# Recurrent block with post-LN and a gated FFN: 465 products of four column tiles written as one product of 128 columns

## The chip, the cores and the metric

The kernel runs on one core of one Trainium2 chip. The time is device microseconds of that core, the median of several executions; a profile of one more execution gives the rows below.

## The reference

A state-space recurrence over 512 steps for 8 sequences, each state 128 wide, then a projection, a layer norm, a gated FFN (128 to 384 and back) and a second layer norm, all in float32. Cut to what matters:

```python
u  = einsum('bsd,nd->bsn', x, Wi) + bi
sp = einsum('bsd,nd->bsn', x, Ws) + bs
def step(state, inp):                       # 512 times, one after another
    u_t, sp_t = inp
    state = tanh(state @ A.T + u_t @ B.T) + sp_t
    return state, state @ C.T
out = einsum('bsn,dn->bsd', ys, Wo) + bo
x = layernorm(x + out)
gate, up = x @ wg.T, x @ wu.T               # wg, wu, wd: integer weights / 127
x = layernorm(x + (silu(gate) * up) @ wd.T)
```

## The kernel before

The sequence is cut into 32 blocks of 16 steps. A block has 16 x 8 = 128 columns (step and batch). The input is kept transposed, 128 features by 4096 columns. The recurrence is kept as h = tanh(z): what depends on x alone is put into PSUM for a whole block ahead (`pre_even`, `pre_odd`, alternately), and each step adds `A_T` times the h of the step before to its own 8 columns.

TensorE's program is an order written out by hand, `period(k, parity)` (L388): 16 slots, one for each step of the chain. In each slot `chain_step` (L317) waits for the h of the step before (`h_ready`), multiplies `A_T` with its 8 columns, and signals `z_ready`; ScalarE's `chain_tanh` (L274, activation at L276) waits for that, writes h and signals `h_ready`. Behind the chain's product each slot has one product that is not in the chain, two in slot 8:

- slot 0 `mix_h`: block k-1's h times the output weights, the last term of the mix that the first layer norm reads (`mix_even`, `mix_odd`)
- slots 1 to 4 `residual` and `down` for block k-2 (`down_ps`)
- slots 5, 7, 13 `pre_x`, `pre_prev_x`, `pre_bias` for block k+1
- slot 6 `turn_x1`: block k-1's normed rows transposed by a product with the identity
- slots 8 (two), 9 `gate`; slots 10 to 12 `up`, for block k-1 (`gate_ps`, `up_ps`)
- slots 14, 15 `mix_bias`, `mix_x` for block k

Every product goes through `mm` (L309), which writes it as four column tiles: 32 output partitions each, the same 128 contraction rows and the same moving operand, the semaphore on the last. A float32 product of one tile is two weight loads and two matmuls on the chip, so a product of four tiles is 8 loads (LDWEIGHTS, engine PEld) and 8 matmuls (MATMUL, engine PE) in the profile. All share line L313. `keep_warm` (L336) multiplies constants in bfloat16 so that TensorE does not idle in the early slots; `mm_part` (L339) does some of the four tiles.

VectorE has the layer norms (`norm1`, `norm2`, with a Newton iteration for the root), the copy of the transposed rows (`copy_x1T`, L656), and the products of the gate (`gated_tiles` L663, `hidden_tiles` L669). ScalarE also has the gate's tanh (L281), in slots 10 to 12 behind the chain's. GpSimd copies x block by block (L239). The program of TensorE is block 0 written out (L440), period 1 without `down`, period 2, a loop over the periods 3 to 30, then the last block and the tail written out.

Of the kernel before, what the change touches and what calls it, by code (L numbers as in the profile page):

```python
# [25 lines left out]
BATCH, SEQ, D, HIDDEN = 8, 512, 128, 384  # L26
STEPS = 16
BLK = STEPS * BATCH
NBLK = SEQ // STEPS
HT = HIDDEN // D  # L30
# [17 lines left out]
def post_ln_recurrent_block(nc, x_t, w_chain, w_out, bo_row, w_gate_up, w_down, out):  # L48
# [5 lines left out]
    with ctx:  # L54
        def sb(name, shape, dt=fp32):
            return ctx.enter_context(nc.sbuf_tensor(name, shape, dt))

        def bank(name):
            return ctx.enter_context(nc.psum_tensor(name, [128, 512], fp32))
# [14 lines left out]
        wgu = sb("wgu", [D, 2 * HIDDEN])  # L74
        wd = sb("wd", [D, HT * D])
        prev_x_T = sb("prev_x_T", [D, 2 * D])
        AWs_T, BWi_T = prev_x_T[:, 0:D], prev_x_T[:, D:2 * D]
        WoC_T = sb("WoC_T", [D, D])
        mix_x_T = sb("mix_x_T", [D, D])
        z_col = sb("z_col", [D, 1])  # L80
        z_wide = sb("z_wide", [D, BLK])

        bi_head, bs_head = (c.to_broadcast([D, HEAD - BATCH]) for c in (bi_col, bs_col))
        out_bias = sb("out_bias", [D, D])
# [3 lines left out]
        row0 = sb("row0", [128, BLK])  # L88
        ident = sb("ident", [128, 128])
        x_blk = sb("x_blk", [D, 2, BATCH + BLK])  # L90
        h = sb("h", [D, 2, BLK])
        x1 = sb("x1", [BLK, 2, D])
        x1_T = sb("x1_T", [D, BLK])
        th = sb("th", [D, HT, BLK])
        gt = sb("gt", [D, HT, BLK])
        hid = sb("hid", [D, HT, BLK])
# [17 lines left out]
        pre = [bank("pre_even"), bank("pre_odd")]  # L114

        mix_bank = [bank("mix_even"), bank("mix_odd")]
        gate_ps, up_ps, down_ps = (bank(n) for n in ("gate_ps", "up_ps", "down_ps"))
# [4 lines left out]
        def mix(parity):  # L122
            return mix_bank[parity][:, 0:D]

        def x1T(parity):
            return mix_bank[parity][:, D:D + BLK]

        def z(k, i, parity):

            at = i * BATCH  # L130
            if isinstance(k, int) and k == 0 and i == 0:
                return mix_bank[0][:, 0:BATCH]
            if isinstance(k, int) and k == 0 and at < HEAD:
                return pre[1][:, at:at + BATCH]
            return pre[parity][:, at:at + BATCH]
# [171 lines left out]
        def _(pe):  # L307

            def mm(out, lhsT, rhs, start, stop):  # L309


                for c in range(0, D, COLS):
                    last = nc.tensor.matmul(out[c:c + COLS, :], lhsT[:, c:c + COLS], rhs,  # L313
                                            start=start, stop=stop, skip_group_check=True)
                return last

            def chain_step(k, i, parity):  # L317

                at = i * BATCH
                rhs = h[:, parity, at - BATCH:at] if i else h[:, 1 - parity, BLK - BATCH:BLK]  # L320
                pe.wait_ge(h_ready, k * STEPS + i)
                mm(z(k, i, parity), A_T, rhs, start=False,
                   stop=True).then_inc(z_ready, 1)

            def pre_x(k, parity):
                pe.wait_ge(x_blk_ready, k + 1)
                mm(pre[parity][:, 0:BLK], BWi_T, x_blk[:, parity, BATCH:BATCH + BLK],
                   start=True, stop=False)

            def pre_prev_x(parity):  # L330
                mm(pre[parity][:, 0:BLK], AWs_T, x_blk[:, parity, 0:BLK], start=False, stop=False)

            def pre_bias(parity):
                mm(pre[parity][:, 0:BLK], ident[:], z_wide[:], start=False, stop=True)

            def keep_warm(columns):  # L336
                mm(warm_ps[:, 0:columns], warm[:, 0:128], warm[:, 0:columns], start=True, stop=True)
# [6 lines left out]
                return last  # L344

            def mix_bias(parity):
                mm(mix(parity), row0[:], out_bias[:], start=True, stop=False)

            def mix_x(parity):
                mm(mix(parity), x_blk[:, parity, BATCH:BATCH + BLK], mix_x_T[:], start=False,  # L350
                   stop=False).then_inc(x_blk_used, 1)

            def mix_h(parity):
                mm(mix(parity), h[:, parity, :], WoC_T[:], start=False,
                   stop=True).then_inc(mix_ready, 1)

            def turn_x1(k, parity):

                pe.wait_ge(x1_ready, k + 1)
                mm(x1T(parity), x1[:, parity, :], ident[:], start=True,  # L360
                   stop=True).then_inc(x1T_ready, 1)

            def gate(k, j):
                pe.wait_ge(x1T_copied, k + 1)
                last = mm(gate_ps[:, j * BLK:(j + 1) * BLK], wgu[:, j * D:(j + 1) * D], x1_T[:],
                          start=True, stop=True)
                if j == HT - 1:
                    last.then_inc(gate_ready, 1)

            def up(j):  # L370
                last = mm(up_ps[:, j * BLK:(j + 1) * BLK], wgu[:, HIDDEN + j * D:HIDDEN + (j + 1) * D],
                          x1_T[:], start=True, stop=True)
                if j == HT - 1:
                    last.then_inc(up_ready, 1)

            def residual(k):

                pe.wait_ge(y_ready, k + 1)
                mm(down_ps[:, 0:D], x1_T[:], ident[:], start=True, stop=False)

            def down(k, j):
                pe.wait_ge(hid_ready, k + 1)
                last = mm(down_ps[:, 0:D], hid[:, j, :], wd[:, j * D:(j + 1) * D],
                          start=False, stop=(j == HT - 1))
                if j == HT - 1:
                    last.then_inc(down_ready, 1)

            def period(k, parity, down_job=True):  # L388
                for i in range(STEPS):
                    chain_step(k, i, parity)  # L390
                    if not down_job and 1 <= i < 5:
                        keep_warm(WARM)
                    if i == 0:
                        mix_h(1 - parity)
                    if i == 1 and down_job:
                        residual(k - 2)
                    if 2 <= i < 2 + HT and down_job:
                        down(k - 2, i - 2)
                    if i == 5:
                        pre_x(k + 1, 1 - parity)  # L400
                    if i == 6:
                        turn_x1(k - 1, 1 - parity)
                    if i == 7:
                        pre_prev_x(1 - parity)
                    if i == 8:
                        if not down_job:
                            pe.wait_ge(weights_ready, 2)
                        gate(k - 1, 0)
                        gate(k - 1, 1)
                    if i == 9:  # L410
                        gate(k - 1, 2)
                    if 10 <= i < 10 + HT:
                        up(i - 10)
                    if i == 13:
                        pre_bias(1 - parity)
                    if i == 14:
                        mix_bias(parity)
                    if i == 15:
                        mix_x(parity)
# [19 lines left out]

            for i in range(1, STEPS):  # L440
                chain_step(0, i, 0)
                if i in (3, 8, 10, 13):
                    keep_warm(WARM)
# [5 lines left out]
                if i == 2:  # L449
                    mm(pre[0][:, HEAD:BLK], AWs_T, x_sb[:, HEAD - BATCH:BLK - BATCH], start=False,  # L450
                       stop=False)
# [3 lines left out]
                if i == 5:  # L455
                    pre_x(1, 1)
                if i == 6:
                    pre_prev_x(1)
                if i == 7:
                    pre_bias(1)  # L460
# [6 lines left out]
                if i == 12:  # L467
                    nc.tensor.matmul(down_ps[0:1, 0:D], bs_col, WoC_T[:], start=True, stop=True,
                                     skip_group_check=True).then_inc(products, 1)
                if i == 14:  # L470
                    pe.wait_ge(folded, 6)
                    mix_bias(0)
                if i == 15:
                    mix_x(0)
# [11 lines left out]
            x_last = x_blk[:, 1, BATCH:BATCH + BLK]  # L486
            for i in range(STEPS):
                chain_step(LAST, i, 1)
                if i == 0:
                    mix_h(0)  # L490
                if i == 1:
                    residual(LAST - 2)
# [5 lines left out]
                if i == 6:  # L498
                    turn_x1(LAST - 1, 0)
# [8 lines left out]
                if i in (10, 11):  # L508
                    up(i - 10)
                if i == 12:  # L510
                    mm_part(mix(1), h[:, 1, :], WoC_T[:], early_tiles, start=False,
                            stop=True).then_inc(mix_ready, 1)
                if i == 13:
                    up(2)
                if i == 14:
                    residual(LAST - 1)
                if i == 15:
# [4 lines left out]
                    stop=True).then_inc(mix_ready, 1)  # L522
# [4 lines left out]
               stop=True).then_inc(x1T_ready, 1)  # L527
            for j in range(HT):
                down(LAST - 1, j)
# [31 lines left out]
            for j in range(HT):  # L561

                pe.wait_ge(hid_ready, LAST + 2 + j)
                last = mm(last_down[:, 0:D], hid[:, j, :], wd[:, j * D:(j + 1) * D],
                          start=False, stop=(j == HT - 1))
# [277 lines left out]
```

## Time and profile before

| | us |
|---|---|
| median of 3 runs | 294.02 |
| their span | 293.89 to 294.07 |
| the profiled execution's own time | 294.08 |
| span of that execution, first to last instruction | 292.4 |
| TensorE busy, matmuls | 262.1 |
| TensorE busy, weight loads | 127.0 |
| VectorE busy | 188.7 |
| ScalarE busy | 108.3 |

The profile gives start and length of every instruction. The ends of matmuls are modelled, and matmuls are pipelined, so busy time of TensorE is not TensorE at its peak. In a timeline a row merges instructions of one kind that follow each other: its first number is the start of the first, its second the time from there to the end of the last, both in us, and x8 says that there are eight. What stands in brackets is the engine's idle time ahead of the row and whom it waited for.

### The profile page before, as it was taken

The page shows a single profiled execution, that of the slowest core. Times are in us where ns is not written, and L with a number is a line of the kernel's source. Part 1 is how long each engine was busy: PE and PEld are TensorE (multiplying, and loading weights), DVE is VectorE, ACT ScalarE, POOL GpSimd, SP SyncE. Part 2 cuts the span into 40 slices and gives each one's busy share as a digit, 9 for nine tenths or more (in the row PEclk, how much of TensorE's full clock was granted, in tenths as well). Part 3 has the DMA queues.
Part 4 walks back from the last instruction along what each step waited for, and adds up shares of the span by engine and source line. Part 5 has one row for each costly group of instructions (what it writes and reads, how often), then busy time and mean ns, then how long its engine had stood idle before and what let it go on. Part 6 is the DMA issues. An engine that isn't in the chain of part 4 may idle for free.

```text
span 292.4 us, 20832 instructions
## 1 busy us (share of the span) xinstructions
PE 262.1 (90%) x8666; PEld 127.0 (43%) x8666; DVE 188.7 (65%) x858; ACT 108.3 (37%) x608; POOL 13.6 (5%) x49
## 2 busy tenths in 40 slices
PE   8899989999999999998999999999999999999994
PEld 5344444444444444444444444444443444444443
DVE  1346666666667667666667666667666667666775
ACT  2333343433334333333343333433334333333430
POOL 2000000000000000000000000000000000000012
PEclk9999999999999999999999999999999999999999
DMA  2310000230000000000000000000000000000000
GB/s 74 101 40 6 15 11 11 87 147 0 9 9 9 9 9 0 9 9 11 9 9 1 8 9 9 9 9 9 0 9 9 9 9 9 0 9 9 9 13 20
DMA packets 6355, 5.44 MB, mean 19 GB/s; under 512 B 705, under 2 KB 5954, under 8 KB 6210
## 3 DMA queue, kind: packets, MB, share of 16 engines
q1 hardware_dynamic: 5906, 4.98, 5.5%
q8 instruction: 14, 0.23, 0.3%
q10 hardware_dynamic: 432, 0.20, 0.2%
q14 instruction: 3, 0.02, 0.0%
HBM read 3.08 MB, written 2.10 MB: 18 GB/s over the span
## 4 chain that ended last, share of the span: by engine, by line
PE 59%; ACT 29%; issue 11%; DVE 0%; POOLq 0%; POOL 0%; DVEq 0%
ACT h L276 29%; PE pre_odd L313 26%; PE pre_even L313 25%; PE gate_ps L313 5%; PE warm_ps L313 1%; PE down_ps L313 0%; POOLq L54 0%; PE up_ps L313 0%; POOL root L262 0%; PE pre_even L342 0%; PE mix_even L313 0%; DVE y L757 0%; PE mix_odd L313 0%; DVE mean_var L741 0%; DVE x_T L783 0%
## 5 line engine op out<-in xcount | busy, mean ns | idle before, releaser
L276 ACT ACTIVATE h<-pre_odd 128x8 f32<-128x8 f32 x260 | 46.1, 177 | 87.9 <-PE pre_odd L313 87.9
L313 PE MATMUL pre_odd<-h,wc 128*32 128x8 f32 x2080 | 64.8, 187 | 12.9 <-ACT h L276 0.2
L276 ACT ACTIVATE h<-pre_even 128x8 f32<-128x8 f32 x251 | 44.5, 177 | 84.7 <-PE pre_even L313 84.7
L313 PEld LDWEIGHTS pre_odd<-h,wc 128*32 128x32 f32 x2080 | 41.1, 108 | 79.9 <-ACT h L276 78.2
L313 PE MATMUL pre_even<-h,wc 128*32 128x8 f32 x2008 | 62.4, 186 | 12.6
L313 PEld LDWEIGHTS pre_even<-h,wc 128*32 128x32 f32 x2008 | 39.6, 108 | 77.6 <-ACT h L276 76.0
L313 PE MATMUL up_ps<-x_T,wgu 128*32 128x128 f32 (+1 forms) x768 | 38.4, 273 | 0.0
L313 PE MATMUL down_ps<-wd,hid 128*32 128x128 f32 x744 | 37.3, 274 | 0.0
L313 PE MATMUL gate_ps<-x_T,wgu 128*32 128x128 f32 (+1 forms) x768 | 30.1, 273 | 0.0
L663 DVE SCALAR_TENSOR_TENSOR gt<-th,gate_ps 128x384 f32<-128x384 f32 x31 | 17.2, 553 | 17.7 <-ACT th L281 17.7
L281 ACT ACTIVATE th<-gate_ps 128x128 f32<-128x128 f32 x93 | 25.3, 272 | 0.0
L624 DVE SCALAR_TENSOR_TENSOR rs<-rs 128x2 f32<-128x2 f32 x122 | 19.6, 161 | 4.2
L619 DVE TENSOR_TENSOR rs<-rs 128x1 f32<-128x1 f32 x122 | 19.5, 160 | 4.2
L239 POOL COPY x_blk<-x_sb 128x136 f32 (+1 forms) x31 | 9.5, 306 | 253.0 <-PE mix_odd L313 126.2
L669 DVE TENSOR_TENSOR hid<-gt,up_ps 128x384 f32<-128x384 f32 x31 | 17.1, 553 | 1.0
L313 PEld LDWEIGHTS gate_ps<-x_T,wgu 128*32 128x32 f32 x768 | 17.5, 112 | 0.3 <-DVE x_T L776 0.3
L313 PEld LDWEIGHTS up_ps<-x_T,wgu 128*32 128x32 f32 x768 | 15.8, 113 | 0.0
L313 PEld LDWEIGHTS down_ps<-wd,hid 128*32 128x32 f32 x744 | 15.4, 113 | 0.1
L612 DVE SCALAR_TENSOR_TENSOR rs<-rs 128x1 f32<-128x1 f32 x61 | 13.4, 220 | 2.2
L595 DVE BATCH_NORM_AGGREGATE mv<-stats 128x2 f32<-128x6 f32 x61 | 11.1, 182 | 5.7
L589 DVE BATCH_NORM_STATS2 stats<-mix_even 128x6 f32<-128x128 f32 x16 | 4.8, 299 | 13.8 <-PE mix_even L313 13.7
L313 PE MATMUL pre_odd<-x_blk,prev_x_T 128*32 128x128 f32 x256 | 13.3, 279 | 0.0
(129 smaller groups left out, 256.0 us busy)
## 6 DMA issues: line engine op xcount, KB each, us to landing
out<-y SPq DMA_DIRECT2D x32, 64.0 KB, 1.5
x_sb<-x_t SPq DMA_DIRECT2D x1, 1536.0 KB, 7.1
wgu_int<-w_gate_up SPq DMA_DIRECT2D x1, 384.0 KB, 3.0
x_sb<-x_t SPq DMA_DIRECT2D x1, 256.0 KB, 3.1
wd_int<-w_down SPq DMA_DIRECT2D x1, 192.0 KB, 2.4
wc<-w_chain SPq DMA_DIRECT2D x2, 64.0 KB, 2.4
wo<-w_out SPq DMA_DIRECT2D x1, 128.0 KB
x_sb<-x_t SPq DMA_DIRECT2D x1, 128.0 KB, 2.5
```

Source lines behind the costliest of these rows:

```text
L239: nc.gpsimd.tensor_copy(x_blk[:, parity, :], x_sb[:, bass.ds(k * BLK - BATCH, BATCH + BLK)]).then_inc(x_blk_ready, 1)
L276: nc.scalar.activation(h[:, parity, i * BATCH:(i + 1) * BATCH], z(k, i, parity), TANH).then_inc(h_ready, 1)
L281: nc.scalar.activation(th[:, j, :], gate_ps[:, j * BLK:(j + 1) * BLK], TANH, scale=0.5).then_inc(th_ready, 1)
L313: last = nc.tensor.matmul(out[c:c + COLS, :], lhsT[:, c:c + COLS], rhs, start=start, stop=stop, skip_group_check=True)
L589: return signal(nc.vector.bn_stats(stats[:, n, :], v))
L595: return signal(nc.vector.bn_aggr(mv[:, n, :], stats[:, n, :]))
L612: signal(nc.vector.scalar_tensor_tensor(out=t, in0=r, scalar=nh, in1=r, op0=ALU.mult, op1=ALU.mult))
L619: return signal(nc.vector.tensor_tensor(t, rs[:, n, 2:3], r, ALU.mult))
L624: return signal(nc.vector.scalar_tensor_tensor(out=root_pair(n), in0=t.to_broadcast([BLK, 2]), scalar=1.5, in1=root_pair(n), op0=ALU.add, ...
L663: return signal(nc.vector.scalar_tensor_tensor(out=gt[:], in0=th[:], scalar=1.0, in1=tiles(gate_ps), op0=ALU.add, op1=ALU.mult))
L669: nc.vector.tensor_tensor(hid[:], gt[:], tiles(up_ps), ALU.mult).then_inc(hid_ready, 1)
```

## The change

A second helper, `mm_whole`, writes a product as one matmul of all 128 columns. The products named in the list above use it, except the first two `gate` products (both in slot 8), which stay with `mm`. The chain's own product, `keep_warm`, `mm_part`, and the products written out for the head and for the tail stay with `mm` or as they were. Order, waits, signals, operands and PSUM places are the same.

```diff
+            def mm_whole(out, lhsT, rhs, start, stop):
+
+                return nc.tensor.matmul(out, lhsT, rhs, start=start, stop=stop, skip_group_check=True)
+
...
             def pre_x(k, parity):
                 pe.wait_ge(x_blk_ready, k + 1)
-                mm(pre[parity][:, 0:BLK], BWi_T, x_blk[:, parity, BATCH:BATCH + BLK],
+                mm_whole(pre[parity][:, 0:BLK], BWi_T, x_blk[:, parity, BATCH:BATCH + BLK],
                    start=True, stop=False)
...
             def mix_h(parity):
-                mm(mix(parity), h[:, parity, :], WoC_T[:], start=False,
+                mm_whole(mix(parity), h[:, parity, :], WoC_T[:], start=False,
                    stop=True).then_inc(mix_ready, 1)
...
             def gate(k, j):
                 pe.wait_ge(x1T_copied, k + 1)
-                last = mm(gate_ps[:, j * BLK:(j + 1) * BLK], wgu[:, j * D:(j + 1) * D], x1_T[:],
-                          start=True, stop=True)
+
+                product = mm_whole if j == HT - 1 else mm
+                last = product(gate_ps[:, j * BLK:(j + 1) * BLK], wgu[:, j * D:(j + 1) * D], x1_T[:],
+                               start=True, stop=True)
```

The same replacement of `mm` by `mm_whole` stands in `pre_prev_x`, `pre_bias`, `mix_bias`, `mix_x`, `turn_x1`, `up`, `residual` and `down`.

## Rows read from the trace of the kernel before

**Rows 1.** The page: busy time by engine, granted clock by slice, chain by engine and line.
```profile
PE 262.1 (90%) x8666; PEld 127.0 (43%) x8666; DVE 188.7 (65%) x858; ACT 108.3 (37%) x608; POOL 13.6 (5%) x49
...
PEclk9999999999999999999999999999999999999999
...
PE 59%; ACT 29%; issue 11%; DVE 0%; POOLq 0%; POOL 0%; DVEq 0%
ACT h L276 29%; PE pre_odd L313 26%; PE pre_even L313 25%; PE gate_ps L313 5%; PE warm_ps L313 1%; PE down_ps L313 0%; POOLq L54 0%; PE up_ps L313 0%; POOL root L262 0%; PE pre_even L342 0%; PE mix_even L313 0%; DVE y L757 0%; PE mix_odd L313 0%; DVE mean_var L741 0%; DVE x_T L783 0%
```

**Rows 2.** The chain in order of time, 100 to 103 us: start, length, what.
```profile
99.98 0.29 PE pre_even L313 x8
100.30 0.19 ACT h L276
```

**Rows 3.** Timeline of one slot (7): start, length, engine, line, operation, output<-inputs.
```profile
104.34 0.16 PEld L313 LDWEIGHTS pre_odd<-h,wc 128*32 128x32 f32 x8 [0.32 <-ACT h L276]
104.35 0.25 PE L313 MATMUL pre_odd<-h,wc 128*32 128x8 f32 x8
...
104.40 0.16 PEld L313 LDWEIGHTS pre_even<-x_blk,prev_x_T 128*32 128x32 f32 x8
104.43 0.41 PE L313 MATMUL pre_even<-x_blk,prev_x_T 128*32 128x128 f32 x8
...
104.66 0.18 ACT L276 ACTIVATE h<-pre_odd 128x8 f32<-128x8 f32 x1 [0.37 <-PE pre_odd L313]
104.89 0.16 PEld L313 LDWEIGHTS pre_odd<-h,wc 128*32 128x32 f32 x8 [0.32 <-ACT h L276]
```

**Rows 4.** Timeline of the slot with two products (8), and the next chain load.
```profile
104.95 0.38 PEld L313 LDWEIGHTS gate_ps<-x_T,wgu 128*32 128x32 f32 x16
...
104.97 0.62 PE L313 MATMUL gate_ps<-x_T,wgu 128*32 128x128 f32 x16
...
105.43 0.16 PEld L313 LDWEIGHTS pre_odd<-h,wc 128*32 128x32 f32 x8
```

**Rows 5.** Timeline of block 0: the single-column product and the next step's tanh.
```profile
11.21 0.38 PE L468 MATMUL down_ps<-WoC_T,wc 128*1 128x128 f32 x2
...
11.98 0.18 ACT L276 ACTIVATE h<-pre_even 128x8 f32<-128x8 f32 x1 [0.37 <-PE pre_even L313]
```

**Rows 6.** Timeline of period 1, slot 8: the late double product, the next tanh.
```profile
17.66 0.25 PE L313 MATMUL pre_odd<-h,wc 128*32 128x8 f32 x8
...
17.79 0.65 PE L313 MATMUL gate_ps<-x_T,wgu 128*32 128x128 f32 x16
...
18.55 0.18 ACT L276 ACTIVATE h<-pre_odd 128x8 f32<-128x8 f32 x1 [0.40 <-PE pre_odd L313]
```

**Rows 7.** Groups of weight loads by shape: line, count, busy us, mean ns.
```profile
L313 PEld LDWEIGHTS up_ps<-x_T,wgu 128*32 128x32 f32 x768 | 15.8, 113 | 0.0
...
L468 PEld LDWEIGHTS down_ps<-WoC_T,wc 128*1 128x1 f32 x2 | 0.1, 84 | 0.0
```

**Rows 8.** Timeline of 104.535 to 104.548 us: matmuls begun by then.
```profile
104.43 0.39 PE L313 MATMUL pre_even<-x_blk,prev_x_T 128*32 128x128 f32 x5
```

**Rows 9.** Timeline: VectorE behind `mix_h`, the load of `turn_x1`, and its copy.
```profile
101.09 0.30 DVE L589 BATCH_NORM_STATS2 stats<-mix_even 128x6 f32<-128x128 f32 x1 [0.90 <-PE mix_even L313]
...
103.38 0.41 DVE L638 TENSOR_SCALAR x<-mix_even,mv,rs 128x128 f32<-128x128 f32 x1
...
103.86 0.16 PEld L313 LDWEIGHTS mix_even<-ident,x 128*32 128x32 f32 x8
...
104.36 0.29 DVE L656 COPY x_T<-mix_even 128x128 f32<-128x128 f32 x1 [0.57 <-PE mix_even L313]
```

**Rows 10.** Timeline: the tail's load behind `down`; the third and the last tanh.
```profile
285.13 0.49 PEld L313 LDWEIGHTS gate_ps<-x_T,wgu 128*32 128x32 f32 x24 [0.31 <-DVE x_T L776]
...
5.94 0.18 ACT L276 ACTIVATE h<-pre_odd 128x8 f32<-128x8 f32 x1 [0.44 <-PE pre_odd L313]
...
283.58 0.18 ACT L276 ACTIVATE h<-pre_odd 128x8 f32<-128x8 f32 x1 [0.37 <-PE pre_odd L313]
```

More of the change, by code:

```diff
@@ L326, in pre_x @@
                 pe.wait_ge(x_blk_ready, k + 1)
-                mm(pre[parity][:, 0:BLK], BWi_T, x_blk[:, parity, BATCH:BATCH + BLK],
+                mm_whole(pre[parity][:, 0:BLK], BWi_T, x_blk[:, parity, BATCH:BATCH + BLK],
                    start=True, stop=False)
             def pre_prev_x(parity):
-                mm(pre[parity][:, 0:BLK], AWs_T, x_blk[:, parity, 0:BLK], start=False, stop=False)
+                mm_whole(pre[parity][:, 0:BLK], AWs_T, x_blk[:, parity, 0:BLK], start=False, stop=False)
             def pre_bias(parity):
-                mm(pre[parity][:, 0:BLK], ident[:], z_wide[:], start=False, stop=True)
+                mm_whole(pre[parity][:, 0:BLK], ident[:], z_wide[:], start=False, stop=True)
             def keep_warm(columns):
@@ L346, in mix_bias @@
             def mix_bias(parity):
-                mm(mix(parity), row0[:], out_bias[:], start=True, stop=False)
+                mm_whole(mix(parity), row0[:], out_bias[:], start=True, stop=False)
             def mix_x(parity):
-                mm(mix(parity), x_blk[:, parity, BATCH:BATCH + BLK], mix_x_T[:], start=False,
+                mm_whole(mix(parity), x_blk[:, parity, BATCH:BATCH + BLK], mix_x_T[:], start=False,
                    stop=False).then_inc(x_blk_used, 1)
             def mix_h(parity):
-                mm(mix(parity), h[:, parity, :], WoC_T[:], start=False,
+                mm_whole(mix(parity), h[:, parity, :], WoC_T[:], start=False,
                    stop=True).then_inc(mix_ready, 1)
@@ L359, in turn_x1 @@
                 pe.wait_ge(x1_ready, k + 1)
-                mm(x1T(parity), x1[:, parity, :], ident[:], start=True,
+                mm_whole(x1T(parity), x1[:, parity, :], ident[:], start=True,
                    stop=True).then_inc(x1T_ready, 1)
@@ L370, in up @@
             def up(j):
-                last = mm(up_ps[:, j * BLK:(j + 1) * BLK], wgu[:, HIDDEN + j * D:HIDDEN + (j + 1) * D],
+                last = mm_whole(up_ps[:, j * BLK:(j + 1) * BLK], wgu[:, HIDDEN + j * D:HIDDEN + (j + 1) * D],
                           x1_T[:], start=True, stop=True)
@@ L378, in residual @@
                 pe.wait_ge(y_ready, k + 1)
-                mm(down_ps[:, 0:D], x1_T[:], ident[:], start=True, stop=False)
+                mm_whole(down_ps[:, 0:D], x1_T[:], ident[:], start=True, stop=False)
             def down(k, j):
                 pe.wait_ge(hid_ready, k + 1)
-                last = mm(down_ps[:, 0:D], hid[:, j, :], wd[:, j * D:(j + 1) * D],
+                last = mm_whole(down_ps[:, 0:D], hid[:, j, :], wd[:, j * D:(j + 1) * D],
                           start=False, stop=(j == HT - 1))
```

## The prediction

> **What bounds the kernel now.** I read the page first, for who is busy and who ends the run. TensorE is busy for 90% of the span, but the chain that ended last spends 59% on TensorE, 29% on ScalarE and 11% on signals between them, and of TensorE's part nearly all belongs to the small 8-column products `pre_odd` and `pre_even` [rows 1]. So the bound is not TensorE's throughput but a loop of latencies: chain product, tanh, signal, chain product. The chain in order of time shows one turn: product from 99.98, tanh from 100.30, eight more turns to the tanh at 104.66 [rows 2, 3], so (104.66 - 100.30) / 8 = 0.545 us for a step. With 512 steps that is 279 of the 292.4 us.
>
> Then I read one step in the timeline, to see what room the other product has [rows 3]. Chain weights load from 104.34, the chain's multiplications end (as modelled) at 104.35 + 0.25 = 104.60, the tanh runs from 104.66 to 104.84, and the next chain load starts at 104.89. The product outside the chain uses the gap: loads from 104.40, multiplications from 104.43 to 104.84. Each product is two rounds of load and multiplication (8 instructions of each kind in four column tiles).
>
> Three other slots show what the step does when the gap is filled differently. Slot 8 holds two products; its multiplications run from 104.97 for 0.62 us, to 105.59, and yet the next chain load starts at 105.43, on time [rows 4]. So, within one tile shape, a chain step may enter 0.16 us before the modelled end of the work ahead of it; what has to be over is the streaming. One product more adds 0.62 - 0.41 = 0.21 us, so a round streams for 0.105 us, and the four rounds are through at 104.97 + 0.42 = 105.39. At the other extreme, the slot with a product of a single column (2 multiplications in place of 8) has the same step, 0.18 + 0.37 = 0.55 us [rows 5]. And in one place the double product came 0.04 us late (17.79, where 17.66 + 0.08 was due) and the step grew to 0.18 + 0.40 = 0.58 us [rows 6]. So lighter work in the gap gives the chain nothing, and heavier work costs nothing until its streaming reaches the next chain load; from there it costs almost one for one.
>
> **The change, part by part.**
>
> **Which products.** Each of the 29 full periods has 15 slots with one product; with 11 in period 1, 11 in the last and 5 in block 0 that makes 435 + 27 = 462 slots, and three `down` products stand behind the chain: 465 in all. The double product of slot 8, the chain, the warming products and what is written out for the head and the tail stay in tiles. Per product 16 instructions become 4, so 465 x 12 = 5580 of TensorE's 17,332 go. Nothing of this is on the path: the single-column slot has as few instructions and no shorter step [rows 5].
>
> **Length of a whole product.** No load of 128 columns is in this trace, so I bound it. A load of 32 columns is listed at 113 ns and one of a single column at 84 ns [rows 7]; 29 / 31 = 0.94 ns a column gives 0.12 us for 128. If the wide load kept the pace of four tiles side by side it would be 0.03 us (104.40 to 104.43 in [rows 3]), and if both rates halved, 0.24. I take 0.12, which four tiles' 0.03 one after another give too. The stream of a round is 0.105 us as above; the fifth multiplication, first of the second round, has begun by 104.548, some 0.11 us behind the first [rows 8]. I take 0.11.
>
> So, if nothing else happens: load from 104.43, when the chain's own streams are in; first multiplication 104.55, with the second load under it; second multiplication 104.66; streaming over at 104.77; modelled end 104.94, against 104.84 now (that fifth multiplication, begun at about 104.54, is listed to end at 104.43 + 0.39 = 104.82, so I let an end lie 0.28 behind a start). The next chain load comes at 104.89, 0.12 us after the streaming ends. In the double slot that margin is 105.43 - 105.39 = 0.04 us, and it is enough. Cost on the path: nothing, 462 times. Even a 0.24 us load ends the second stream at 104.43 + 0.48 = 104.91 and costs 0.02, or 9 us in all; a 0.03 us load gives no gain. Ends for this term: 0 and +9 us, taken 0.
>
> **Later results.** Each result comes 0.10 us later. The longest sequence that hangs on this is `mix_h`, statistics at 101.09, `x1` from 103.38 to 103.79, `turn_x1` in slot 6 at 103.86, its copy at 104.36, `gate` at 104.95 [rows 4, 9]. VectorE waits for `mix_h` (0.90 us idle), so all of this shifts: `x1` is visible at 103.79 + 0.10 + 0.05 = 103.94, and `turn_x1` waits in TensorE's queue with the chain's next step behind it. Its streams end at 103.94 + 0.12 + 0.22 = 104.28, still before the chain load at 104.34. Its result is 0.18 later than now at most (0.08 from the start, 0.10 from its length), the copy ends by 104.36 + 0.18 + 0.29 = 104.83 and is seen at 104.88, before `gate` at 104.95. Cover of 0.07 us is left; if it were gone, one slot in 16 would slip by the difference. Cost: 0.
>
> **The tail.** Three `down` products stand behind the chain. Whole, the row of them ends about 0.1 us later (one exposed load), and TensorE's next load waits 0.31 us for `x_T` there anyway, until 285.13 [rows 10]. Cost: 0.
>
> **The change of shape.** What the trace cannot show is a switch between 32-column tiles and the whole array: every instruction in it has the tile form (or one column). Two switches enter each of 462 slots. Bounds: nothing, if the array takes the one behind the other as it takes tiles; and at the top, that each side waits for the modelled end of the other, its load included. Then the whole product's load starts at 104.60, its second multiplication at 104.83, its end is 105.11, and the next chain load moves from 104.89 to 105.11: 0.22 us x 462 = 102 us. I take nothing, since the nearest rows, the overlapping products of [rows 4], show the chain entering under running work; but those rows are within one shape, and this is the open term of the sum.
>
> A rule speaks against that choice: the Trainium skill, TensorEngine Tiling (Array Packing), Tiling Modes (Key Properties), says "Mode switching requires drain: Changing tiling mode (not just tile) drains the TensorE". No row of this trace shows a switch of mode, so it neither agrees nor disagrees; the two drain rivals below are what it would do here.
>
> **Sum.** The profiled execution took 294.08 us (span 292.4), beside a median of 294.02. 294.08 + 0 = 294.1 us.
>
> **The rivals.**
>
> **Full drain, both ways.** At each switch the array empties before the other shape's load may start. Worked out above: step 0.545 + 0.22 = 0.765 us, 294.1 + 102 = 396 us. For it: nothing in the trace shows the two shapes overlapping. Against it: inside a shape, load and multiplication overlap what runs ahead.
>
> **Half drain: multiplications wait, loads run ahead.** The whole product's load is over at 104.55, but it multiplies only from 104.60; its end is 104.60 + 0.11 + 0.28 = 104.99; the chain's first multiplication, due 0.03 after its load, at 104.92, slips by 0.07. 462 x 0.07 = 32, so 326 us. It decides from the point where entering waits longer than the 0.05 us that the load hides. If only the chain's return waits for the end at 104.94, with its load, the slip is 0.05: 462 x 0.05 = 23, so 317 us.
>
> **The clock falls.** Granted is 2.4 GHz (9 or more tenths in each slice [rows 1]). In the head, at the lower level, a step with light work took 0.18 + 0.44 = 0.62 us [rows 10]: 512 x 0.075 = 38, so 332 us. Against it: a whole product streams as long, 0.21 us, as four tiles do.
>
> **Faster.** The 509 steps from 5.94 to 283.58 [rows 10] take 277.64 us, 0.24 more than 509 x 0.545; the few irregular steps might go with fewer instructions to fetch. 293.7 us at best, and that hardly counts as faster.
>
> **How the numbers follow.** About 0.2% (0.6 us) is what a measurement of this kernel can tell from no change. No cost: 0.50, at 294.1, with its own range of 293.7 to 295. Full drain 0.18; half drain or a wait on the return alone 0.22 (303 to 328); lower clock 0.02; a small slip of the later results or of a slow load 0.04 (295 to 303). Something faster 0.04. So faster 0.04, same 0.50, slower 0.46. The range leaves out the full drain and the clock, 0.20, and reaches from 293.5 to 328 us.
>
> **What would show it.** Right: the chain step stays 0.545 us in every slot; whole products end some 0.10 us later; TensorE's instructions fall by 5580; the copy of `x1T` moves by 0.1 to 0.2 us. Full drain: the step is about 0.76 us in whole slots and 0.545 in slot 8, and the whole load starts after the chain's end. Half drain: loads on time, multiplications late. Wrong in the length term: a gap between the two multiplications of a product much above 0.11 us, or a chain load held while a stream still runs.

## The result, and the profile after

The changed kernel takes 317.83 us (317.73 to 317.94), the kernel before in the same runs 294.06: 1.0809 times as long, 95% interval 1.0795 to 1.0823. The profiled execution has a span of 315.8 us. The forecast of no change is wrong. The time lies within the range, but in the part of it (303 to 328 us) that belongs to the half drain, a rival.

The page of the changed kernel answers to [rows 1]:

```profile
PE 310.0 (98%) x5876; PEld 233.3 (74%) x5876; DVE 188.5 (60%) x858; ACT 108.6 (34%) x608; POOL 13.5 (4%) x49
...
PEclk9999999999999999999999999999999999999999
...
PE 96%; issue 1%; ACT 1%; DVE 0%; POOLq 0%; POOL 0%; DVEq 0%
PE down_ps L319 16%; PE pre_odd L313 15%; PE pre_even L313 14%; PE up_ps L319 12%; PE mix_even L319 8%; PE mix_odd L319 8%; PE pre_odd L319 6%; PE pre_even L319 6%; PE gate_ps L313 5%; PE gate_ps L319 4%; ACT h L276 1%; PE warm_ps L313 1%; POOLq L54 0%; POOL root L262 0%; PE up_ps L313 0%
```

The instructions went as counted: 2 x 5876 = 11,752, 5580 fewer. But the last chain has changed its nature. ScalarE's 29% and the signals' 11% are down to 1% each, and the whole products (L319) now stand in it: TensorE runs from one product straight into the next, and the tanh is no longer what it waits for. The granted clock held.

The timeline of one slot answers to [rows 3] (start, length, engine, line, operation, output<-inputs):

```profile
107.47 0.16 PEld L313 LDWEIGHTS pre_even<-h,wc 128*32 128x32 f32 x8
107.47 0.25 PE L313 MATMUL pre_even<-h,wc 128*32 128x8 f32 x8
107.65 0.30 PEld L319 LDWEIGHTS mix_even<-mix_x_T,x_blk 128*128 128x128 f32 x2
107.65 0.49 PE L319 MATMUL mix_even<-mix_x_T,x_blk 128*128 128x128 f32 x2
107.79 0.18 ACT L276 ACTIVATE h<-pre_even 128x8 f32<-128x8 f32 x1 [0.42 <-PE pre_even L313]
108.07 0.16 PEld L313 LDWEIGHTS pre_odd<-h,wc 128*32 128x32 f32 x8
```

The step is 0.18 + 0.42 = 0.60 us (108.07 - 107.47), where it was 0.545. The whole product's load starts 0.18 behind the chain's load; in [rows 3] the other load came after 0.06. The tanh ends at 107.97 and its signal would be there at 108.02; the chain's load starts at 108.07, and the bracket with the wait for ScalarE is gone from it.

Three narrow windows of the same timeline place the single multiplications. In the first, up to 107.545 us, all eight of the chain have begun (up to 107.543 it was seven); in the second and third, up to 107.86 and 107.87, one and then both of the whole product have:

```profile
107.47 0.25 PE L313 MATMUL pre_even<-h,wc 128*32 128x8 f32 x8
...
107.65 0.38 PE L319 MATMUL mix_even<-mix_x_T,x_blk 128*128 128x128 f32 x1
...
107.65 0.49 PE L319 MATMUL mix_even<-mix_x_T,x_blk 128*128 128x128 f32 x2
```

So the whole load follows the start of the chain's last multiplication (8 columns) by 107.65 - 107.545 = 0.10 us, and the chain's load follows the start of the second whole multiplication by 108.07 - 107.865 = 0.20, which is some 0.107 of streaming (the prediction read 0.105 to 0.11) and 0.10 of waiting. Each change of width holds the next load for about 0.10 us after the streams are in. TensorE's line for a slot, which is the sum of its work and its waits from one chain load to the next, is 0.18 (to the whole load) + 0.215 (load and first stream) + 0.20 (second stream and wait) = 0.595 us, longer than the loop of 0.545.

Slot 8, whose products stayed in tiles, is as in [rows 4]: the next chain load comes 0.55 behind the last one (112.84 and 113.39), while the products' modelled end is at 113.54.

```profile
112.84 0.16 PEld L313 LDWEIGHTS pre_odd<-h,wc 128*32 128x32 f32 x8
112.84 0.25 PE L313 MATMUL pre_odd<-h,wc 128*32 128x8 f32 x8
112.90 0.38 PEld L313 LDWEIGHTS gate_ps<-x_T,wgu 128*32 128x32 f32 x16
112.92 0.62 PE L313 MATMUL gate_ps<-x_T,wgu 128*32 128x128 f32 x16
...
113.39 0.16 PEld L313 LDWEIGHTS pre_odd<-h,wc 128*32 128x32 f32 x8
```

Over the whole run 462 of 511 steps take 0.596 to 0.597 us and the rest 0.545: 462 x 0.0515 = 23.8 us, and 294.06 + 23.8 = 317.9.

The tail shows whole products without a change of width between them, the three `down` behind the chain, and then tiles again:

```profile
307.75 0.74 PEld L319 LDWEIGHTS down_ps<-wd,hid 128*128 128x128 f32 x6
307.76 0.94 PE L319 MATMUL down_ps<-wd,hid 128*128 128x128 f32 x6
308.62 0.16 PEld L313 LDWEIGHTS gate_ps<-x_T,wgu 128*32 128x32 f32 x8
```

Six loads of 188 ns each lie within 0.74 us, one every 0.11, with no gap. The tail's `gate` load comes 308.62 - 307.03 = 1.59 us behind the last tanh, against 285.13 - 283.58 = 1.55 in [rows 10].

### The profile page after: what moved, and what is told of

Same layout as the page of the kernel before. It is cut to its first block, busy times and chain, and to the rows that moved or that the text cites. A ratio compares the mean times of both kernels' runs of the same rounds, so it can differ in the third digit from the quotient of the medians.

```text
span 315.8 us, 15252 instructions
## 1 busy us (share of the span) xinstructions
PE 310.0 (98%) x5876; PEld 233.3 (74%) x5876; DVE 188.5 (60%) x858; ACT 108.6 (34%) x608; POOL 13.5 (4%) x49
## 4 chain that ended last, share of the span: by engine, by line
PE 96%; issue 1%; ACT 1%; DVE 0%; POOLq 0%; POOL 0%; DVEq 0%
PE down_ps L319 16%; PE pre_odd L313 15%; PE pre_even L313 14%; PE up_ps L319 12%; PE mix_even L319 8%; PE mix_odd L319 8%; PE pre_odd L319 6%; PE pre_even L319 6%; PE gate_ps L313 5%; PE gate_ps L319 4%; ACT h L276 1%; PE warm_ps L313 1%; POOLq L54 0%; POOL root L262 0%; PE up_ps L313 0%
## 5 line engine op out<-in xcount | busy, mean ns | idle before, releaser
L319 PE MATMUL up_ps<-x_T,wgu 128*128 128x128 f32 x186 | 45.4, 326 | 0.0
L319 PE MATMUL down_ps<-wd,hid 128*128 128x128 f32 x186 | 44.9, 325 | 0.0
L319 PEld LDWEIGHTS up_ps<-x_T,wgu 128*128 128x128 f32 x186 | 27.7, 188 | 2.0
L319 PEld LDWEIGHTS down_ps<-wd,hid 128*128 128x128 f32 x186 | 27.5, 188 | 2.0
L313 PE MATMUL gate_ps<-x_T,wgu 128*32 128x128 f32 (+1 forms) x520 | 20.0, 272 | 0.0
L595 DVE BATCH_NORM_STATS2 stats<-mix_odd 128x6 f32<-128x128 f32 x15 | 4.5, 299 | 18.8 <-PE mix_odd L319 18.8
L319 PE MATMUL pre_odd<-x_blk,prev_x_T 128*128 128x128 f32 x64 | 15.6, 326 | 0.0
L319 PE MATMUL gate_ps<-x_T,wgu 128*128 128x128 f32 x62 | 15.1, 326 | 0.0
L319 PE MATMUL down_ps<-ident,x_T 128*128 128x128 f32 x62 | 15.1, 326 | 0.0
```

Source lines behind the costliest of these rows:

```text
L319: return nc.tensor.matmul(out, lhsT, rhs, start=start, stop=stop, skip_group_check=True)
L595: return signal(nc.vector.bn_stats(stats[:, n, :], v))
```

## The experiments

The theory after this reading: a change of tile width makes TensorE wait about 0.10 us ahead of the next load, in its own line; a step is the longer of that line and the loop of 0.545 us. The rivals: the waits belong to wide products as such, or a change of width delays the chain by a fixed amount, or all of it is something that the whole products bring together.

**One group of products alone.** Only `up` is whole.

```diff
-                last = mm(up_ps[...], wgu[...], x1_T[:], start=True, stop=True)
+                last = nc.tensor.matmul(up_ps[...], wgu[...], x1_T[:], start=True, stop=True, ...)
```

> Only the 93 products of `up` (slots 10 to 12) are whole; all others are four tiles as before. Theory (TensorE waits about 0.10 us at each change of tile width, so a slot with one whole product takes 0.596 us in place of 0.545): only slots 10 to 12 grow, and 93 x 0.052 = 4.8 us are added: 298.9 us. Rival (the cost is not the slot's own, but something that all whole products together bring, such as the granted clock of 0.998 or later results for VectorE): the slots do not change one by one, and the time lies near 294 or near 318 us.

298.81 us, ratio 1.0163 (1.0146 to 1.0180). The slots 10 to 12 take 0.597, the others, but for a few, 0.545. In the timeline of that run (here the tanh of slot 10, at the steady 0.37 us of idle time, and the weight loads of the three whole products):

```profile
107.63 0.30 PEld L371 LDWEIGHTS up_ps<-x_T,wgu 128*128 128x128 f32 x2
...
107.77 0.18 ACT L276 ACTIVATE h<-pre_odd 128x8 f32<-128x8 f32 x1 [0.37 <-PE pre_odd L313]
...
108.23 0.30 PEld L371 LDWEIGHTS up_ps<-x_T,wgu 128*128 128x128 f32 x2
...
108.83 0.30 PEld L371 LDWEIGHTS up_ps<-x_T,wgu 128*128 128x128 f32 x2
```

The cost belongs to the slot that has the whole product, and adds up: 93 x 0.052 = 4.8 us.

**Narrower tiles, as many changes.** Each product outside the chain as two tiles of 64.

```diff
-                return nc.tensor.matmul(out, lhsT, rhs, ...)
+                for c in range(0, D, 64):
+                    last = nc.tensor.matmul(out[c:c + 64, :], lhsT[:, c:c + 64], rhs, ...)
+                return last
```

> Each of the 465 products as two tiles of 64 columns, the chain still in tiles of 32: as many changes of width as with whole products, and shorter loads. Theory (the two waits lie in TensorE's own line, which sets the step only where it is longer than the loop of 0.545): the line is 0.18 to the load, 0.055 of load in place of 0.107, two streams of 0.107, 0.096 of wait, 0.55 us in all, so the step stays within 0.005 us of 0.545 and the time is 294 to 297 us, with the waits still to be seen. Rival (each change of width delays the chain by a fixed amount): 0.052 us a slot as before, 318 us.

295.38 us, ratio 1.0043 (1.0026 to 1.0059), in the timeline:

```profile
150.10 0.16 PEld L313 LDWEIGHTS pre_even<-h,wc 128*32 128x32 f32 x8 [0.17 <-ACT h L276]
150.10 0.25 PE L313 MATMUL pre_even<-h,wc 128*32 128x8 f32 x8
150.28 0.20 PEld L320 LDWEIGHTS up_ps<-x_T,wgu 128*64 128x64 f32 x4
...
150.65 0.16 PEld L313 LDWEIGHTS pre_even<-h,wc 128*32 128x32 f32 x8 [0.17 <-ACT h L276]
```

The wait is there again: the other load comes 0.18 behind the chain's. But the shorter load brings the line down to the loop, and of 24 us 1.3 are left. A fixed delay of the chain is ruled out. That the product is 128 columns wide matters only through the length of its load.

**Shorter streams.** Some products stream fewer columns.

```diff
+            def mm_cols(n, out, lhsT, rhs, start, stop):
+                return nc.tensor.matmul(out[:, 0:n], lhsT, rhs[:, 0:n], start=start, stop=stop, ...)
```

> Whole products as in the change, but the `down` products stream 64 of their 128 columns and `mix_h`, `mix_x`, `pre_prev_x`, `pre_bias` 96 of 128; the rest of these outputs is left out. Theory (TensorE's line is load, two streams and two waits of 0.10): slots with 128 columns 0.596; with 96 the last stream is 0.027 shorter, 0.57; with 64 the last stream is 0.053 shorter, 0.545. Added: 248 slots x 0.052 + 124 x 0.025 = 16 us, so 310 us. Rival (a fixed delay of the chain at each change): 0.596 in all of them, 318 us.

469.85 us: the experiment brought down the clock, and its time says nothing about the theory. In the table by stretch (length, busy time of each engine, granted clock, DMA):

```profile
6.00:20.00 14.00, 13.16 (x298) 8.11 (x298) 4.30 (x19) 4.65 (x27) 0.30 (x1) 1.00 0.24 73
20.00:40.00 20.00, 20.00 (x275) 15.63 (x273) 9.28 (x41) 5.22 (x30) 0.60 (x2) 0.64 0.02 6
40.00:100.00 60.00, 60.00 (x707) 46.71 (x708) 23.53 (x108) 13.65 (x78) 1.20 (x4) 0.50 0.09 32
```

Until then, at 2.4 GHz, the steps behind 96 columns took 0.57 us and those behind 64 columns 0.545. To have this at the full clock, a second run shortened only two products:

```diff
-                last = mm_whole(down_ps[:, 0:D], hid[:, j, :], ...)
+                last = mm_cols(64 if j == 0 else D, down_ps[:, 0:D], hid[:, j, :], ...)
...
-                mm_whole(pre[parity][:, 0:BLK], ident[:], z_wide[:], start=False, stop=True)
+                mm_cols(96, pre[parity][:, 0:BLK], ident[:], z_wide[:], start=False, stop=True)
```

> Whole products as in the change; only the first `down` product streams 64 of its 128 columns and `pre_bias` 96 of 128, the rest of these two outputs is left out. With so few shortened products the granted clock should stay at 2.4 GHz. Theory: the step is 0.545 behind the first `down` (30 slots), 0.57 behind `pre_bias` (31 slots), 0.597 in the other 401 slots: 294.1 + 401 x 0.052 + 31 x 0.025 = 315.7 us. Rival (a fixed delay of the chain at each change): 0.597 in all of them, 318 us.

315.47 us, ratio 1.0729 (1.0711 to 1.0747), against 315.7 from the line and 318 from a fixed delay. Its timeline has all three lengths; the chain's loads around a product with 64 columns, with 128 and with 96 are:

```profile
108.56 0.16 PEld L313 LDWEIGHTS pre_odd<-h,wc 128*32 128x32 f32 x8
...
109.11 0.16 PEld L313 LDWEIGHTS pre_odd<-h,wc 128*32 128x32 f32 x8
...
109.70 0.16 PEld L313 LDWEIGHTS pre_odd<-h,wc 128*32 128x32 f32 x8
...
115.02 0.16 PEld L313 LDWEIGHTS pre_odd<-h,wc 128*32 128x32 f32 x8
...
115.20 0.46 PE L323 MATMUL pre_even<-z_wide,ident 128*128 128x96 f32 x2
...
115.59 0.16 PEld L313 LDWEIGHTS pre_odd<-h,wc 128*32 128x32 f32 x8
```

108.56 to 109.11 is a step of 0.545 behind 64 columns, 109.11 to 109.70 of 0.597 behind 128, and 115.02 to 115.59 of 0.57 behind 96 (the last digits from all slots of the kind). The slip shrinks with the length of the stream.

**Two whole products in one slot.**

```diff
-                product = mm_whole if j == HT - 1 else mm
+                product = mm_whole
```

> The two `gate` products of slot 8 are whole as well. Theory: two products in one slot have two changes of width, as one has, and TensorE's line becomes 0.18 + 0.107 + four streams of 0.11 + 0.096 = 0.82 us; 31 x (0.82 - 0.545) = 8.5 us more than the change, 326.3 us. Rival (a fixed 0.052 for each slot that changes width): slot 8 at 0.60, 319.4 us; or for each whole product: 321 us.

326.10 us, ratio 1.1088 (1.1069 to 1.1106). The timeline of slot 8:

```profile
144.96 0.16 PEld L313 LDWEIGHTS pre_even<-h,wc 128*32 128x32 f32 x8
...
145.14 0.52 PEld L319 LDWEIGHTS gate_ps<-x_T,wgu 128*128 128x128 f32 x4
145.14 0.71 PE L319 MATMUL gate_ps<-x_T,wgu 128*128 128x128 f32 x4
...
145.78 0.16 PEld L313 LDWEIGHTS pre_even<-h,wc 128*32 128x32 f32 x8
```

0.82 us, as the line gives with one pair of waits; the second product adds its two streams and no wait.

**A longer loop.** A second tanh ahead of each tanh of the chain, in both kernels.

```diff
+                nc.scalar.activation(junk[:], z(k, i, parity), TANH)
                 nc.scalar.activation(h[:, parity, i * BATCH:(i + 1) * BATCH], z(k, i, parity), TANH)
```

> The kernel before, with a second tanh of the same 8 columns into an unused place ahead of each tanh of the chain: ScalarE's part of the loop grows. In the trace of before, ScalarE starts an instruction 0.07 us after the start of a chain tanh that is ahead of it (106.30 and 106.37), so the loop becomes about 0.615 us and the time 294 + 512 x 0.07 = 330 us.

> The changed kernel with the same second tanh. Theory (a step is the longer of the loop and TensorE's line with its two waits): the loop is now 0.615, the line 0.596, so the 24 us go away, and the time is that of the padded kernel before, 330 us, within 1 us. Rival (the change of width delays the chain itself): 330 + 24 = 354 us.

329.19 us (1.1196 times the kernel before, 1.1178 to 1.1215) and 329.39 us (1.1204, 1.1185 to 1.1223): with a loop of 0.614 us the 24 us are gone. The timeline of the padded changed kernel shows the waits still in place, 0.18 from the chain's load to the whole load, now covered by ScalarE:

```profile
150.05 0.16 PEld L315 LDWEIGHTS pre_even<-h,wc 128*32 128x32 f32 x8
...
150.23 0.30 PEld L321 LDWEIGHTS pre_odd<-z_wide,ident 128*128 128x128 f32 x2
...
150.37 0.18 ACT L277 ACTIVATE junk<-pre_even 128x8 f32<-128x8 f32 x1 [0.20 <-PE pre_even L315]
150.44 0.17 ACT L278 ACTIVATE h<-pre_even 128x8 f32<-128x8 f32 x1
150.67 0.16 PEld L315 LDWEIGHTS pre_even<-h,wc 128*32 128x32 f32 x8
```

**No change of width.** Three kernels have one width for the chain and the rest. First everything in two tiles of 64:

```diff
-                for c in range(0, D, COLS):
-                    last = nc.tensor.matmul(out[c:c + COLS, :], lhsT[:, c:c + COLS], rhs,
+                for c in range(0, D, 64):
+                    last = nc.tensor.matmul(out[c:c + 64, :], lhsT[:, c:c + 64], rhs,
```

> The kernel before with every product that goes through the tile helper, the chain's too, as two tiles of 64 columns: wider tiles and no change of width in the steady periods. Theory (the 0.10 us belong to the change of width): the next load follows the chain's last multiplication without a gap, as in the kernel before; the chain's two loads take 0.053 in place of 0.027 each, so the step is 0.545 + 0.05 = 0.60 us and the time 294 + 512 x 0.053 = 321 us. Rival (the wait belongs to tiles wider than 32): a gap of 0.10 us before the load of the other product, as with two tiles of 64 beside a chain in tiles of 32.

Two executions took 304.68 and 307.98 us, from which the ratio is 1.0416 (1.0351 to 1.0481); two more took 309.92 (the profiled one) and 310.09. None is near 321. In the timeline:

```profile
151.51 0.20 PEld L313 LDWEIGHTS pre_odd<-h,wc 128*64 128x64 f32 x4 [0.25 <-ACT h L276]
151.51 0.29 PE L313 MATMUL pre_odd<-h,wc 128*64 128x8 f32 x4
151.62 0.20 PEld L313 LDWEIGHTS up_ps<-x_T,wgu 128*64 128x64 f32 x4
...
151.84 0.18 ACT L276 ACTIVATE h<-pre_odd 128x8 f32<-128x8 f32 x1 [0.39 <-PE pre_odd L313]
```

Here the other load comes 0.11 behind the chain's, though the chain's own two loads are twice as long as in the run with mixed widths, where it was 0.18. So the wait belongs to the change, not to tiles wider than 32. The step was overestimated. It is 0.565: the tanh follows the chain's load by 0.33, where [rows 3] have 0.32, so the longer loads cost 0.01 to 0.02 and not 0.05; why so little is not shown. The time of this execution also holds a late clock: until 33 us the steps took 0.667. At 0.565 throughout, 512 x 0.02 = 10 us more than before, about 304 us, is an estimate for the kernel without that.

Then everything whole, once with the warming products whole, once with these in tiles:

```diff
-                for c in range(0, D, COLS):
-                    last = nc.tensor.matmul(out[c:c + COLS, :], lhsT[:, c:c + COLS], rhs, ...)
-                return last
+                return nc.tensor.matmul(out, lhsT, rhs, start=start, stop=stop, skip_group_check=True)
```

> Every product that goes through the tile helper is whole, the chain's too, so the width never changes in the steady periods. Theory (the 0.10 us belong to the change of width): no gap between the chain's last multiplication and the next load; but the chain's two loads of 128 columns stand in the loop, 0.107 each in place of 0.027, so the step is 0.545 + 0.16 = 0.705 us and the time 294 + 512 x 0.16 = 376 us. Rival (the 0.10 us belong to whole products as such, or to loads of 128 columns): the gap of 0.10 us stays, and the line of TensorE is 0.107 + 0.107 + 0.10 + 0.107 + 0.107 + 0.107 + 0.10 = 0.73 us, 389 us.

> Every product whole, the chain's too, but the warming products of the head in four tiles, so that the granted clock rises in the head as in the kernel before. Theory: where the clock is 2.4 GHz there is no gap between the chain's last multiplication and the next load, and the step is 0.545 + 0.16 = 0.705 us; where it is 1.2 GHz the four loads of a slot follow one another at 0.213 us, as in the run with everything whole, and the step is 0.86. Time between 376 us (the clock stays up) and 474 us (it falls at once). Rival (a wait at whole products as such): a step of 0.73 us or more with a gap of 0.10 us ahead of a load.

474.15 and 475.21 us; neither 376 nor 389. The second run's timeline covers the moment at which its clock fell (8.21 us):

```profile
7.32 0.30 PEld L312 LDWEIGHTS pre_odd<-h,wc 128*128 128x128 f32 x2
...
7.63 0.10 PEld L339 LDWEIGHTS warm_ps<-const-bfloat16-1.0 128*32 128x32 bf16 x4
...
7.74 0.18 ACT L276 ACTIVATE h<-pre_odd 128x8 f32<-128x8 f32 x1 [0.48 <-PE pre_odd L312]
7.97 0.30 PEld L312 LDWEIGHTS pre_odd<-h,wc 128*128 128x128 f32 x2 [0.23 <-ACT h L276]
...
8.19 0.51 PEld L312 LDWEIGHTS pre_even<-z_wide,ident 128*128 128x128 f32 x2
```

At 2.4 GHz a whole chain takes 0.10 us more from its load to the tanh (load at 7.32, tanh at 7.74: 0.42, where [rows 3] have 0.32), not the 0.16 expected. The other load stands 8.19 - 7.97 = 0.22 behind the chain's first, which is the chain's two loads, one after the other; there is no room for a wait of 0.10 in it. In the slot before, the load of the warming product, which is in tiles of 32, stands 7.63 - 7.32 = 0.31 behind the chain's first, about 0.10 more: there the width changes. After that the clock is down, and the timeline of the first run shows how such a slot goes on:

```profile
150.82 0.50 PEld L312 LDWEIGHTS pre_even<-h,wc 128*128 128x128 f32 x2
...
151.20 0.55 PEld L316 LDWEIGHTS down_ps<-wd,hid 128*128 128x128 f32 x2
...
151.45 0.18 ACT L276 ACTIVATE h<-pre_even 128x8 f32<-128x8 f32 x1 [0.68 <-PE pre_even L312]
...
151.68 0.50 PEld L312 LDWEIGHTS pre_even<-h,wc 128*128 128x128 f32 x2
```

The chain's second load starts at 150.99 and the product's first 0.21 later, at 151.20, which is the pace of loads at this clock, so there is no wait between them here either. A step is 0.86 us. It is not the four loads of 0.213 back to back that the second expectation names: the next chain load comes at 151.68, 0.05 behind the end of the tanh (151.45 + 0.18 = 151.63), as in the kernel before, so the step is the loop, with 0.63 from the chain's load to its tanh. What a whole chain would cost at the full clock throughout stays open; the clock did not stay up in either run.

## Why the prediction was right or wrong

**What bounds the kernel, and that lighter work gives nothing.** Held. With the loop made longer, both kernels take the same time; nothing in any run made a step shorter than 0.545.

**The products and instructions.** Held: 462 slots changed their step, and no others; 5580 instructions went.

**Length of a whole product.** Held within 0.02 us. From the whole load to the second multiplication it is 107.865 - 107.65 = 0.215 us, against 0.23. The Trainium skill, TensorE: Matmul & The Clock Gate, LDWEIGHTS (loading the stationary operand), has the time of a load as its columns over 1.2 GHz, whatever the rows; worked out from that, 0.107 us is the estimate for 128 columns. At 2.4 GHz the traces agree, with six loads at 0.11 in the tail and 0.215 for load and stream together; in the run with everything whole, at the lower clock, the loads follow at 0.213, twice that, and there the measurement decides. The upper end of this term, 9 us, was summed wrongly: two loads of 0.24 are over at 104.91, and only then could the second multiplication stream, until 105.02, which is 0.13 behind the chain load's time, or 60 us in all. The measured load lies far from that bound.

**Later results, the tail.** Held as far as the run can show it: the copy of `x1T` starts 112.35 - 111.65 = 0.70 us behind the chain load of slot 6, where it was 104.36 - 103.80 = 0.56, and slot 8, which waits for the copy, stayed at 0.545. The cover of 0.07 us was not put to the test, though. The slots ahead had grown, so `x1` was done at 111.48, 0.35 before `turn_x1` loaded at 111.83, where before it was 0.07 (103.79 and 103.86). The tail is 0.04 us longer, where nothing was forecast; the wait for the change back to tiles is in it.

**The change of shape.** This is the step that failed: "I take nothing, since the nearest rows, the overlapping products of [rows 4], show the chain entering under running work". Those rows were within one shape, and between shapes each side waits. The rule of the Trainium skill that spoke against it, TensorEngine Tiling (Array Packing), Tiling Modes (Key Properties), "Mode switching requires drain", is what the runs show, for 128 and for 64 columns beside 32, in both directions; the price that it has here is 0.10 us at each change.

**The rivals.** The full drain had the kind right, since loads wait too and on both sides, and the size wrong: 0.22 us a slot against 0.052. It let each side wait for the modelled end of the other, 0.26 from the chain's load to the whole load and 0.28 from the second multiplication to the chain's load. Measured are 0.18 and 0.20. Of its 0.77 us for the line, 0.16 were these two terms and 0.015 the load and stream; 0.595 is left, 0.05 above the loop. The half drain gave a time near the measured one (317 us for a wait on the return alone, 326 with multiplications waiting on both sides) by a mechanism that the runs do not show, and that is luck: it let the loads run ahead, which they do not, and its 317 us came from a wait for the modelled end alone, where there are two waits and neither lasts that long. That the stated range holds the result is owed to this rival, and so to the same luck. Lower clock and faster did not happen.

**The margin.** The forecast had 0.12 us between the end of streaming and the next chain load. It set the start of the whole load too late by 0.02 (0.09 behind the chain's load for 0.07 without the wait) and load and streams too long by 0.02 (0.34 for 0.215 + 0.107), so about 0.15 was there. Two waits of 0.10 use that up and leave 0.05 over, which is the step's growth. The other margin, 0.04 us in the double slot, was read too wide: in [rows 6] the product comes 0.04 late and the step grows by 0.03, so about 0.01 was there.

## What to carry to other kernels

Keep one tile width on TensorE through a tight sequence: each change costs about 0.10 us ahead of the next load, and nothing is loaded in its shadow. Put the sum of a slot (loads, streams, two waits) beside the latency of the loop that it hides under; what counts is only what sticks out, so 0.2 us of waiting showed as 0.05, and a longer loop made it vanish, a shorter load nearly so (1.3 of 24 us were left). Several products behind one change pay for it once.

## What the runs showed of the hardware that was not expected

The price of a change of width: the next load comes 0.10 us after the last streams are in, from 32 to 128 columns, from 32 to 64, and back, the same in each case; the modelled ends of the matmuls, 0.18 to 0.28 us behind their starts, are no guide to it.

The clock with shorter streams: when seven of sixteen slots streamed fewer columns, TensorE's granted clock fell to 1.2 GHz at 25.6 us and stayed there for 430 us, though the profile has TensorE busy for 99% of the span; with two of sixteen shortened it held. With everything whole it fell at 8.2 us in one kernel; in the other the steps took 0.86 us or more from the start. What brings it down is not shown.

A granted clock that the table does not show: the run with everything whole has 1.00 in every stretch up to its end, while its loads of 128 columns take up to 333 ns and follow one another at 0.213 us, as in the run whose table has 0.50, and not 188 ns and 0.107 as at 2.4 GHz. Its first record of a change is a rise at 465.9 us. The same holds for the run with everything in tiles of 64: the table has 1.00 from the start, the steps took 0.667 until 33 us, and the first record is a rise at 33.4. Durations decide there, not the column.
